# Attention and feed-forward block: pieces of q and k turned by DMA, scores one step later, second normalisation on ScalarE

**Trace summary.** One profiled execution on the slowest core, in us unless ns is written; L12 is line 12 of the kernel. 1 busy time (PEld: TensorE's weight loads), 2 busy tenths in 40 slices (PEclk: granted clock), 3 DMA queues, 4 the chain that ended last, 5 costly groups with the idle time before them and its releaser, 6 DMA issues.

```text
span 217.1 us, 8020 instructions
## 1 busy us (share of the span) xinstructions
PE 184.1 (85%) x3308; PEld 143.5 (66%) x3308; DVE 189.3 (87%) x348; ACT 146.3 (67%) x226; POOL 117.9 (54%) x166
## 2 busy tenths in 40 slices
PE   1172889999999999999999789959799999986693
PEld 0161768888888888888888645456566566654592
DVE  6628968799999999999999757999999999999992
ACT  2021367778977778987777778867487878878511
POOL 7330864687677687767675501465165444655430
PEclk9996699999999999999999999988999999999679
DMA  4270111011211011100000000000101011010103
GB/s 110 82 206 10 51 53 49 14 44 51 54 53 49 27 32 53 51 27 29 8 3 3 3 3 2 3 0 0 48 5 48 0 48 51 0 48 0 48 0 97
DMA packets 14835, 7.95 MB, mean 37 GB/s; under 512 B 1072, under 2 KB 14576, under 8 KB 14800
## 3 DMA queue, kind: packets, MB, share of 16 engines
q1 hardware_dynamic: 14272, 7.20, 11.6%
q10 hardware_dynamic: 528, 0.25, 0.4%
HBM read 5.35 MB, written 2.10 MB: 34 GB/s over the span
## 4 chain that ended last, share of the span: by engine, by line
PE 44%; DVE 23%; issue 13%; POOL 13%; DMA 2%; ACT 1%; SPq 1%; DVEq 0%; POOLq 0%; ACTq 0%
POOL y_raw L406 8%; PE bank_o L1022 8%; PE banks_p L992 7%; PE banks_p L964 5%; PE banks_s L1006 5%; DVE frac L835 4%; DVE banks_p L842 4%; PE banks_p L974 4%; PE bank_o L1032 4%; PE banks_p L960 3%; DMA bkv_rep<-in_L_xattn_bkv_dram 2%; DVE y_raw L850 2%; DVE act_q L856 2%; PE banks_p L943 2%; DVE seg L829 2%
## 5 line engine op out<-in xcount | busy, mean ns | idle before, releaser
L406 POOL TENSOR_TENSOR y_raw<-g_lo,y_raw 128x1024 f32<-128x1024 f32 x15 | 35.4, 2363 | 36.4 <-DVE frac L835 35.4
L1144 PEld LDWEIGHTS bank_o<-w,act_q 128*128 128x128 f32 x224 | 29.9, 211 | 6.6 <-DVE act_q L856 5.9
L460 ACT ACTIVATE probs<-banks_s 128x512 f32<-128x512 f32 x64 | 33.0, 610 | 1.2 <-PE banks_s L1006 1.1
L334 POOL TENSOR_TENSOR parts<-qk_hat,parts 128x512 f16<-128x512 f32 x16 | 18.6, 1160 | 26.6 <-DVE parts L635 26.6
L1144 PE MATMUL bank_o<-w,act_q 128*128 128x128 f32 x224 | 31.4, 299 | 1.5 <-DVE act_q L856 1.3
L1129 PE MATMUL banks_s<-x2T,w 128*128 128x512 f32 x60 | 31.2, 602 | 0.0
L521 ACT ACTIVATE g_lo<-seg,gelu_lo 128x1024 f32<-128x1024 f32 x16 | 18.4, 1150 | 9.1 <-DVE seg L829 9.1
L530 ACT ACTIVATE banks_p<-seg,gelu_hi 128x1024 f32<-128x1024 f32 x16 | 17.9, 1118 | 8.8 <-DVE y_raw L850 8.8
L992 PE MATMUL banks_p<-ident,parts 128*128 128x128 f16 x256 | 19.6, 219 | 1.8 <-POOL parts L334 1.6
L1022 PE MATMUL bank_o<-probs,v_blk 128*32 128x64 f32 x1024 | 20.7, 222 | 0.0
L611 DVE TENSOR_SCALAR xn_all<-x_all,stats,rstd 128x128 f32<-128x128 f32 x32 | 20.1, 667 | 0.0
(11 more groups left out here) (114 smaller groups left out, 427.4 us busy)
## 6 DMA issues: line engine op xcount, KB each, us to landing
x_all<-in_x_dram SPq DMA_DIRECT2D x16, 128.0 KB, 2.9
c_in<-in_ctx_dram SPq DMA_DIRECT2D x16, 128.0 KB, 2.4
out_dram<-x_all SPq DMA_DIRECT2D x7, 256.0 KB, 2.3
w<-in_L_ffn_w_dram SPq DMA_DIRECT2D x2, 256.0 KB, 3.2
out_dram<-x_all SPq DMA_DIRECT2D x2, 128.0 KB, 1.9
b_rows<-in_L_ffn_b_dram SPq DMA_DIRECT2D x1, 192.0 KB, 3.6
wkv_raw<-in_L_xattn_Wkv_dram ACTq DMA_DIRECT2D x1, 128.0 KB, 2.9
bkv_rep<-in_L_xattn_bkv_dram SPq DMA_DIRECT2D x1, 128.0 KB, 5.4
```

What stands on the lines that cost most here:

```text
L334: g.tensor_tensor(low_slot, qk_hat[:].rearrange("p w t (h d) -> p w (t h) d", d=DH), high_slots[:, :, :, 0, :], ALU.subtract).then_inc(S[" ...
L406: g.tensor_tensor(y_raw[u][:], g_lo[n % 3][:], y_raw[u][:], ALU.add).then_inc(S[f"gelu{u}_done"], 1)
L460: a.activation(probs[i][:].rearrange("p t g n -> p (t g n)"), bank_s(i), ACT.Exp).then_inc(S["probs_ready"], 1)
L1144: last = t_.matmul(out, act_q[u][:, c, P * t:P * t + P], w2[:, CH // UNITS * u + c, :], start=False, stop=(u == UNITS - 1 and t == GT - 1 ...
```

**Old kernel.**

| | before |
|---|---|
| runs, us | 219.82, 220.97, 218.77 |
| span of the profiled execution, us (its own time is not recorded beside it) | 217.1 |
| busy over the span, us: TensorE, VectorE, ScalarE, GpSimd | 184.1, 189.3, 146.3, 117.9 |
| busy from 75 to 100 us (attention steps): the same four | 25.0, 24.0, 20.4, 18.5 |
| busy from 135 to 160 us (feed-forward): the same four | 20.6, 24.4, 18.1, 11.1 |

**Computes.**

```python
def attention(x, c, Wq, bq, Wkv, bkv, q_gamma, k_gamma):
    q = heads(x @ Wq.T + bq)
    k, v = heads(c @ Wkv.T + bkv)                  # 16 heads of 8
    q, k = rms_norm(q, q_gamma), rms_norm(k, k_gamma)
    return softmax(q @ k.T / sqrt(8)) @ v          # per sequence and head

x = x + attention(layernorm(x), ctx, ...)
x = x + ffn(layernorm(x), w1, b1, w2, b2)          # 512 wide, piecewise linear gelu, rounded to 1/256
```

**Modification.** The pieces get two buffers, and the sync engine's queue turns each side (q, k) of a step, 128x1024 f16, by one DMA transpose from SBUF to SBUF. TensorE's turns and the two copies out of PSUM are gone. TensorE, ScalarE, VectorE and GpSimd handle scores, exponentials and the product with v one step later than before. The second layer norm's statistics lie beside the first's, so that GpSimd computes both pairs of inverse deviations with one power per step, three steps later for the second; VectorE forms the offset (minus mean times inverse deviation) and ScalarE applies scale and offset, where VectorE subtracted and multiplied.

```diff
+        parts = [sb(f"parts{k}", [P, 2 * K_BASE + 32], F16) for k in range(2)]
...
+        partsT = [sb(f"partsT{buf}", [P, 2, 2, KT, P], F16) for buf in range(2)]
...
 sync
+            def turn_parts(s):
+                sp.wait_ge(S["hi_ready"], s + 1)
+                sp.wait_ge(S["shift_ready"], s + 1)
+                sp.wait_ge(S["lo_ready"], s + 1)
+                wait(sp, "scores_ready", 4 * (s - 1))
+                for which in range(2):
+                    sp.dma_start_transpose(partsT[s % 2][:, which, :, :, :].rearrange("p t k n -> p (t k) n"),
+                                           side(s % 2, which)).then_inc(S[f"parts_t{s % 2}"], 16)
+            for s in range(STEPS):
+                if runs(s + 2, STEPS):
+                    load_c(s + 2, s % 2)
+                if runs(s + 4, STEPS):
+                    load_x(s + 4)
+                turn_parts(s)
...
 gpsimd, norms(i): first = tokens of step i + 2, second = those of step i - 4
+                g.tensor_scalar(var_eps[:, cols], st[:, cols, 2], 1.0 / DIM, LN_EPS, ALU.mult, ALU.add).then_inc(S["ln_var"], 1)
...
+                g.tensor_tensor(rs[:, cols], var_eps[:, cols], minus_half[:, cols], ALU.pow).then_inc(S["ln_rstd"], 1)
...
 scalar
-            def copy_parts(s):
-                wait(act, "parts_t", 2 * s + 1)
-                wait(act, "scores_ready", 4 * s)
-                a.activation(partsT[0][:].rearrange("p q k n -> p (q k n)"), bank_qkT, ACT.Copy).then_inc(S["parts_t_copied0"], 1)
+            def norm_x2(s):
+                wait(act, "ln2_offset", s + 1)
+                for t in range(2):
+                    a.activation(xn2_all[:, tok(s, t, 2)], x_all[:, tok(s, t, 2)], ACT.Identity, bias=offset2[s % 2][:, t:t + 1],
+                                 scale=rstd[s % 2][:, 2 + t:3 + t]).then_inc(S["xn2_ready"], 1)
             def step(s):
                 if runs(s + 1, STEPS):
                     square(s + 1)
-                if runs(s, STEPS):
-                    copy_parts(s)
-                if runs(s + 1, STEPS):
                     rms(s + 1)
-                if runs(s - 1, STEPS):
-                    copy_outT(s - 1)
+                if runs(s - 2, STEPS):
+                    copy_outT(s - 2)
                 if runs(s + 2, STEPS):
                     copy_in(s + 2)
-                if runs(s, STEPS):
+                if runs(s - 4, STEPS):
+                    norm_x2(s - 4)
+                if runs(s - 1, STEPS):
                     for i in range(4):
-                        exps(s, i)
+                        exps(s - 1, i)
...
 vector
-            def norm_x2(s):
-                wait(dve, "ln2_rstd", s + 1)
-                for t in range(2):
-                    v.tensor_scalar(xn2_all[:, tok(s, t, 2)], x_all[:, tok(s, t, 2)], stats2[:, t, 1:2], rstd2[:, t:t + 1],
-                                    ALU.subtract, ALU.mult).then_inc(S["xn2_ready"], 1)
+            def offset_x2(s):
+                wait(dve, "ln_rstd", s + 7)
+                wait(dve, "xn2_ready", 2 * (s - 1))
+                v.scalar_tensor_tensor(offset2[s % 2][:], stats[s % 2][:, 2:4, 1], -1.0, rstd[s % 2][:, 2:4],
+                                       ALU.mult, ALU.mult).then_inc(S["ln2_offset"], 1)
-            def copy_parts(s):
-                wait(dve, "parts_t", 2 * s + 2)
-                wait(dve, "scores_ready", 4 * s)
-                v.tensor_copy(partsT[1][:].rearrange("p q k n -> p (q k n)"), bank_qkT).then_inc(S["parts_t_copied1"], 1)
...
 tensor
             def scores(s, t):
-                wait(pe, ("parts_t_copied0", "parts_t_copied1")[t], s + 1)
+                wait(pe, f"parts_t{s % 2}", 32 * (s // 2 + 1))
...
             def step(s, par):
-                if runs(s, STEPS):
-                    transpose_parts(s, 0)
-                if runs(s - 1, STEPS):
-                    times_v(s - 1, 0, (par + 3) % 4)
+                if runs(s - 2, STEPS):
+                    times_v(s - 2, 0, (par + 2) % 4)
                 if runs(s + 1, STEPS):
                     project_v(s + 1)
-                if runs(s, STEPS):
-                    transpose_parts(s, 1)
+                if runs(s - 2, STEPS):
+                    times_v(s - 2, 1, (par + 2) % 4)
                 if runs(s - 1, STEPS):
-                    times_v(s - 1, 1, (par + 3) % 4)
-                if runs(s, STEPS):
-                    scores(s, 0)
+                    scores(s - 1, 0)
                 if runs(s + 2, STEPS):
                     transpose_in(s + 2, par % 2)
-                if runs(s, STEPS):
-                    scores(s, 1)
                 if runs(s - 1, STEPS):
-                    out_back(s - 1)
+                    scores(s - 1, 1)
+                if runs(s - 2, STEPS):
+                    out_back(s - 2)
                 if runs(s + 2, STEPS):
                     project_qk(s + 2)
```

More of the change, by code:

```diff
@@ L95, in xattn_ffn @@
         pick16 = sb("pick16", [P, P], F16)
-        ln_eps = sb("ln_eps", [P, 2])
-        minus_half = sb("minus_half", [P, 2])
+        minus_half = sb("minus_half", [P, 4])
         rms_eps = sb("rms_eps", [P, 1])
@@ L125, in xattn_ffn @@
         c_in = [sb(f"c_in{k}", [P, 2, DIM]) for k in range(2)]
-        stats = sb("stats", [P, 2, 3])
+        stats = [sb(f"stats{k}", [P, 4, 3]) for k in range(2)]
         stats_guard = sb("stats_guard", [P, 6])
         moments = sb("moments", [P, 1, 2])
[L130 to L134, removed]
+        var_eps = sb("var_eps", [P, 4])
+        rstd = [sb(f"rstd{k}", [P, 4]) for k in range(2)]
+        offset2 = [sb(f"offset2{k}", [P, 2]) for k in range(2)]
         xn2_all = sb("xn2_all", [P, TOKENS])
@@ L142, in xattn_ffn, with side, slot, both @@
         qk_hat = sb("qk_hat", [P, 2, 2, DIM])
[L145 to L154, removed]
+        parts = [sb(f"parts{k}", [P, 2 * K_BASE + 32], F16) for k in range(2)]
+        def side(buf, which):
+            return parts[buf][:, K_BASE * which:K_BASE * which + SIDE]
+        def slot(buf, which, n):
+            return side(buf, which).rearrange("p (g s d) -> p g s d", s=4, d=DH)[:, :, n, :]
+        def both(buf, offset, stride):
+            return parts[buf][:, offset:offset + 2 * stride].rearrange("p (w r) -> p w r", w=2)[:, :, 0:SIDE].rearrange(
                 "p w (g s d) -> p w g s d", s=4, d=DH)
-        high_slots = both(0, K_BASE + DH)[:, :, :, 0:2, :]
-        low_slot = both(2 * DH, K_BASE - 2 * DH)[:, :, :, 0, :]
-        partsT = [sb(f"partsT{t}", [P, 2, KT, P], F16) for t in range(2)]
+        high_slots = [both(buf, 0, K_BASE + DH)[:, :, :, 0:2, :] for buf in range(2)]
+        low_slot = [both(buf, 2 * DH, K_BASE - 2 * DH)[:, :, :, 0, :] for buf in range(2)]
+        partsT = [sb(f"partsT{buf}", [P, 2, 2, KT, P], F16) for buf in range(2)]
         probs = [sb(f"probs{i}", [P, 2, 2, P]) for i in range(4)]
@@ L199, in xattn_ffn @@
             in_t in_t_copied qk_proj qk_squared ms_ready ms_logged rms_ready qk_normed
-            hi_ready shift_ready lo_ready parts_t parts_t_copied0 parts_t_copied1 scores_ready probs_ready v_proj v_evac
+            hi_ready shift_ready lo_ready parts_t0 parts_t1 scores_ready probs_ready v_proj v_evac
             pv_done outT_copied out_back den_ready attn_ready x1_ready
@@ L235, in tok @@
             return bass.ds((step_or_group * tiles_per + tile) * P, P)
-        LOOP_FROM, LOOP_TO = 4, STEPS - 4
         @block.sync
@@ L301, in _ @@
                             pattern=[[-1, P]], channel_multiplier=1).then_inc(S["identity_ready"], 1)
-            g.memset(ln_eps[:], LN_EPS).then_inc(S["consts_set"], 1)
             g.memset(minus_half[:], -0.5).then_inc(S["consts_set"], 1)
[L304 to L328, removed]
+            pool.wait_ge(S["consts_set"], 1)
@@ new lines, in centre, with scale, norms @@
+            def centre(out, x, mean, n, done):
+                return g.tensor_tensor(out, x.rearrange("p (t d) -> p t d", t=n), mean.to_broadcast([P, n, DIM]), ALU.subtract).then_inc(S[done], 1)
+            def scale(out, by, n, done):
+                return g.tensor_tensor(out, out, by.unsqueeze(2).to_broadcast([P, n, DIM]), ALU.mult).then_inc(S[done], 1)
+            def norms(i):
+                first, second = runs(i + 2, STEPS), runs(i - 4, STEPS)
+                cols = slice(0 if first else 2, 4 if second else 2)
+                st, rs = stats[i % 2], rstd[i % 2]
+                if first:
+                    wait(pool, "ln_stats", i + 3)
+                    wait(pool, "in_t", i + 2)
+                if second:
+                    wait(pool, "ln2_stats", i - 3)
+                wait(pool, "xn2_ready", 2 * (i - 5))
+                wait(pool, "ln_rstd", i + 2)
+                g.tensor_scalar(var_eps[:, cols], st[:, cols, 2], 1.0 / DIM, LN_EPS, ALU.mult, ALU.add).then_inc(S["ln_var"], 1)
+                if first:
+                    centre(xn[:], x_all[:, (i + 2) * 2 * P:(i + 3) * 2 * P], st[:, 0:2, 1:2], 2, "xn_centred")
```

(158 more changed lines are left out.)

13 lines of the change are left out of this document (1 added, 12 removed).

**Estimate beforehand.** The prediction took TensorE to bound the attention loop, then ScalarE's round to leave little slack, and VectorE to bound the feed-forward stage: 219.8 - 10.5 + 4 - 2, about 211 us, range 202 to 245 us.

**Effect.** The kernel now needs 3.1% more time.

The changed kernel is slower: 227.44 us (median of four runs, 224.63 to 228.3) against 219.84 us, a ratio of 1.031 (95% interval 1.023 to 1.039). The profiled execution took 227.91 us, with a span of 226.1 us.

What follows compares the result with a forecast made beforehand.

Steps and rivals of the forecast that it cites:

- the first term: Attention loop: a step takes 5.6 us, 0.7 us less, which saves 10.5 us over 15 steps.
- TensorE's 1.03 us a step: Attention loop: TensorE sets the pace at 6.29 us a step; losing its two turns leaves 5.26 us.
- ScalarE's round: Attention loop: about 4.7 us of work and some 0.8 us idle during VectorE's sums, about 5.5 us a step.
- The longer pipeline: Start and end: one more pipeline step, with a transfer's landing (2.3 us) unhidden, gives back about 4 us.
- The feed-forward part: Feed-forward stage: VectorE bounds it and sheds part of the last normalisations, about 2 us less.
- The transposes: DMA queue, each step: 512 KB in 2048 packets of 256 B take 3.6 us, which hides.
- The rival that was named: Attention loop: transposes cut to 64 B, 8192 packets, 14.4 us a step, kernel about 340 us; slower overall 0.32.

**Why the prediction was wrong.**

It forecast 211 us, faster, with a range from 202 to 245; the kernel takes 227.4 us, slower; it lies in the range by the range's width and not by the sum. The sum was 219.8 - 10.5 for steps of 5.6 us + 4 for a longer pipeline - 2 in the feed-forward part. The main cause of the miss is the first term: a steady step takes 6.79 us, against 6.41 before, because the second normalisation was put on ScalarE ahead of the exponentials and made a serial round with VectorE's program that became the new limit. With the normalisation moved out of that round, and the rest of the change kept, a step took 5.91 us and the kernel 217.8. In the profiled spans, the time up to the last squares was to fall by 10.5 us and grew by 4.2; the drain behind them, where 4 us were allowed for both ends, grew by 6.8. So the steps are 14.7 us off the sum, 8.7 of them in the eight steady steps, of which moving the normalisation gave back 7.1; the pipeline's drain is 2.8 off, though against the kernel before it is the larger part of the 9.0 us that were lost.

**TensorE's 1.03 us a step, right and worthless.** The prediction credited the time of the turns to the step. TensorE did set the pace before (busy 51.2 of 51.3 us in eight steps), and it did lose the turns: now it was busy 43.3 of 54.3 us. The step grew from 6.41 to 6.79 us all the same.

**ScalarE's round, the step that failed.** The prediction saw that ScalarE's copy of the turned pieces had lain over VectorE's sums, that a wait would open there, and put ScalarE's round at 5.5 us: 4.7 of work and 0.8 of waiting. Measured were 5.10 of work and 1.55 of waiting a step: 0.75 for the sums, 0.51 for the turned inputs, 0.29 for the offset from VectorE. The two normalisations took 0.88 us where 0.6 was assumed, and two of the three waits were put at nothing. Above all the path was left out: the normalisation waits for an offset that stands late in VectorE's program, and the exponentials and the next squares stand behind the normalisation. In the chain of waits that makes 0.50 us of squares, 3.47 on VectorE, 0.88 of normalisation and 1.94 of exponentials, 6.79 us, with neither TensorE nor a transfer in it. The proof is the run with the normalisation moved between the squares and the logarithm, one step later: ScalarE did the same work, its waits fell by 7.1 us in eight steps, and so did the steps, to 5.91 us. The kernel took 217.8 us beside 218.7 for the kernel before, level with it or up to 1% faster (ratio 0.990, 0.985 to 0.995), with transposes and later scores still there.

The Trainium skill, page "PSUM — Partial Sum Buffer", section "Engine vs sequencer instructions", says that the queues of ScalarE, VectorE and GpSimd are strictly first in, first out; the trace agrees: the exponentials, whose scores were there, start only after the normalisation that waited 0.29 us for its offset.

**The longer pipeline: right in kind, too small.** 4 us were allowed for both ends. The drain alone cost 6.82 us (from the last squares to the feed-forward part's first rounding, 12.16 us before and 18.98 after), and the time up to the eighth squares (ScalarE's squares of q and k, one each step) 1.12 us. After the last squares three sets of scores, exponentials and products follow instead of two, one after the other. From 122 to 124 us TensorE worked 0.53 of 2.00 us; its granted clock, 1.00 until then, was 0.50 (1.2 GHz) from 126 to 128 us and 0.74 over the drain, where the kernel before kept 1.00. The prediction priced a transfer's landing; what had to be priced was one more round of dependent work on three engines. With the scores put back by a step, the drain was 13.25 us, at the same clock of 0.74, and the whole kernel 232.2 us, since TensorE then waited for the transposes (7.0 us in eight steps) and a step took 7.41 us.

**The feed-forward part, right.** 2 us less were forecast from VectorE's lighter load, and 89.29 became 87.28 us, with VectorE busy 78.75 us instead of 81.47. With the normalisation back on VectorE it was 90.48 us.

**The transposes, right.** The forecast was 2048 packets and 3.6 us a step, hidden; no row had shown a transpose, so the packet's size was a guess that came out. The queue's packets grew by 33,792, or 2112 a step, and its share of the engines' time from 11.6% of 217.1 us to 34.8% of 226.1 us: 53.5 us, 3.3 us a step, if the loads took what they took before. They were hidden: a third transpose in each step, with the DMA share at 0.97, left the step at 6.79 us. The rival that was named, transposes cut so fine that the DMA engines set the pace at 340 us, did not come; the kernel ended on the slower side by another way, which the prediction had at hand in ScalarE's round and judged too small.

The Trainium skill, page "Advanced Engine Details and Errata", section "X-Bar Transpose (TRN2)", expects 350 to 400 GB/s of a transpose. Here 8.40 MB took the 53.5 us, an estimated 157 GB/s while their packets ran; the measurement decides, and even that price stayed off the path.

**What stays open.** In the moved normalisation the new place and the delay of one step were not tried apart; the wait for the offset, which a delay alone can remove, was 0.29 us a step, the wait for the sums 0.75. The first seven steps saved nothing, and the normalisation's place is not why: with it moved, the eighth squares began at 64.85 us, against 64.38 in the kernel before and 65.50 in the changed one. The order of the loads is part of it (64.50 us with the loads of c issued earlier); the rest is not explained. Two steps of the changed kernel before the second normalisation sets in took 5.68 and 5.77 us, but the next step without one, in the run with it moved, took 7.07. The runs were not combined: whether the moved normalisation and the earlier loads add up was not tried, nor a drain in which the last steps drop the delay. In the run with the normalisation moved, the drain was 16.67 us at a clock of 0.90; how its 2.3 us divide between the freed exponentials and the clock is not separated.

**What to carry to other kernels.**

When the engine that sets the pace is relieved, the next limit is rarely another engine's busy time: write out each in-order program as a round, with every wait that stands in it and what ends that wait, and add it up before crediting a saving. Work moved to another engine can hide in a hole of that engine's program, and lengthens the round where other engines' results must pass behind it; here the same two normalisations of 0.88 us, moved from the one to the other and one step later, gave back 0.88 us a step. One more step of pipeline hides a transfer in every step and is paid for at the end with a whole round of dependent work.

**What the hardware showed that was not expected.**

A normalisation of 128x128 with scale and offset took ScalarE 485 ns, not far below the 600 ns of an activation with four times the elements. A DMA transpose of 128x1024 f16 took the issuing queue 1.23 to 2.26 us, 1.30 in the median, so that a load behind two of them left over 2.5 us later; that delayed c in the first steps. The landing of the transposes (median, from their issue) grew from 3.2 us at a DMA share of 0.55 in the steady stretch to 4.2 at 0.83, with the normalisation moved, and 4.3 at 0.97, with a third transpose in each step.
